# A hybrid of spectral block, attention and mixture of experts: a new order of SyncE's weight loads and row copies, and the first layer's small loads divided between two queues

### What is the reference?

```python
x = conv_block(x)                   # fft2, two complex block layers (8 blocks of 24), softshrink, irfft2, + x
t = to_tokens(x)                    # 4 images x 256 tokens, 192 channels
t = t + attention(layernorm(t))     # 12 heads of 16, qkv and output projections with biases
t = t + experts(layernorm(t))       # a shared expert, and 2 of 16 experts per token (192 -> 384 -> 192, silu)
out = from_tokens(t)
```

```python
o1r = relu(einsum('bhwni,nio->bhwno', xr, w1[0]) - einsum('bhwni,nio->bhwno', xi, w1[1]) + b1[0])
o1i = relu(einsum('bhwni,nio->bhwno', xi, w1[0]) + einsum('bhwni,nio->bhwno', xr, w1[1]) + b1[1])
o2r = einsum('bhwno,noi->bhwni', o1r, w2[0]) - einsum('bhwno,noi->bhwni', o1i, w2[1]) + b2[0]
o2i = einsum('bhwno,noi->bhwni', o1i, w2[0]) + einsum('bhwno,noi->bhwni', o1r, w2[1]) + b2[1]
```

### Which lines change?

SyncE's order of spreads and expert groups is new, and its explicit wait for all tokens is gone. In the first layer each of the two queues now loads half of the blocks of w1 and then half of those of w2; the bias b1 has a semaphore of its own; VectorE negates w1 ahead of the last of the four spectrum evictions. The number of copies in each queue stays the same.

```diff
         bank = [grid[:, i, :] for i in range(QUAD)] + [ctx.enter_context(nc.psum_tensor(f"bank{i}", [128, 512], F32)) for i in range(QUAD, 8)]
 
 
-        names = """idle_set folded_ready ld_fwd ld_const ld_w1 ld_w2 ld_res ld_attn ld_qkv ld_shared ld_gu ld_dn
+        names = """idle_set folded_ready ld_fwd ld_const ld_w1 ld_b1 ld_w2 ld_res ld_attn ld_qkv ld_shared ld_gu ld_dn
         zeroed w_zeroed w_spread filled eps_set negated
         spec_done spec_act spec_dve hid_done hid_ready y_done y_clipped y_ready img_done img_ready
         tok_done tok_ready tok_b_ready stats_ready mv_ready std_ready rstd_ready xhat_ready
@@ -407,15 +407,14 @@
             queue.dma_start(pix[:, b],
                             a["x"][b].rearrange("c h w -> (c h w)").rearrange("(k p c) -> p k c", k=2, p=128)).then_inc(ld_pix[b], 16)
 
-        def load_blocks(queue, dst, src, sem):
-
-            for k in range(2):
-                i, o = slice(BLK * k, BLK * k + BLK), slice(BLK * k, BLK * k + BLK)
-                im = slice(IM + BLK * k, IM + BLK * k + BLK)
-                block_k = src.rearrange("r (q k) i o -> k r i q o", k=2)[k]
-                for r in range(2):
-                    queue.dma_start(dst[i, :, r, o], block_k[r]).then_inc(sem, 16)
-                    queue.dma_start(dst[im, :, 1 - r, o], block_k[r]).then_inc(sem, 16)
+        def load_blocks(queue, dst, src, sem, k):
+
+            i, o = slice(BLK * k, BLK * k + BLK), slice(BLK * k, BLK * k + BLK)
+            im = slice(IM + BLK * k, IM + BLK * k + BLK)
+            block_k = src.rearrange("r (q k) i o -> k r i q o", k=2)[k]
+            for r in range(2):
+                queue.dma_start(dst[i, :, r, o], block_k[r]).then_inc(sem, 16)
+                queue.dma_start(dst[im, :, 1 - r, o], block_k[r]).then_inc(sem, 16)
 
 
         @block.sync
@@ -424,7 +423,8 @@
             for b in (1, 3):
                 load_pixels(sp, b)
             sp.wait_ge(S["zeroed"], 3)
-            load_blocks(sp, w2, a["w2"], S["ld_w2"])
+            load_blocks(sp, w1, a["w1"], S["ld_w1"], 1)
+            load_blocks(sp, w2, a["w2"], S["ld_w2"], 1)
 
             sp.dma_start(w2[GC:GC + 1, :, :, :], a["b2"].rearrange("r n o -> r (n o)").rearrange("r (q c) -> q r c", c=GC).unsqueeze(0)).then_inc(S["ld_w2"], 16)
             sp.dma_start(inv, a["tables_f32"][:, F_INV:F_IDENT].rearrange("p (k n) -> p k n", k=3)).then_inc(S["ld_const"], 16)
@@ -492,13 +492,12 @@
                     sp.dma_start(qk_sb[0:128:2, slot - (forms.stop - forms.start):slot, part, :],
                                  dense[64 * part:64 * part + 64, p % 2, forms, :]).then_inc(spread_qk[p % 2], 16)
 
+            load_down(*DN_GROUPS[0])
             spread_rows(0)
             load_gate_up(*GU_GROUPS[0])
-            load_down(*DN_GROUPS[0])
-            sp.wait_ge(S["tok_ready"], B)
-            load_down(*DN_GROUPS[1])
             spread_rows(1)
             spread_rows(2)
+            load_down(*DN_GROUPS[1])
             load_gate_up(*GU_GROUPS[1])
             spread_rows(3)
             load_gate_up(*GU_GROUPS[2])
@@ -641,17 +640,18 @@
                 load_pixels(act, b)
 
             act.wait_ge(S["zeroed"], 5)
-            load_blocks(act, w1, a["w1"], S["ld_w1"])
+            load_blocks(act, w1, a["w1"], S["ld_w1"], 0)
             with nc.allow_non_contiguous_dma(reason="a bias per channel"):
                 for r in range(2):
-                    act.dma_start(b1[IM * r:IM * r + GC, :], a["b1"][r].rearrange("n o -> (n o)").rearrange("(q p) -> p q", p=GC)).then_inc(S["ld_w1"], 16)
+                    act.dma_start(b1[IM * r:IM * r + GC, :], a["b1"][r].rearrange("n o -> (n o)").rearrange("(q p) -> p q", p=GC)).then_inc(S["ld_b1"], 16)
+            load_blocks(act, w2, a["w2"], S["ld_w2"], 0)
 
             for b in range(B):
                 act.wait_ge(S["spec_done"], 2 * b + 1)
                 act.activation(spec[:, 0:2, b * MODES:(b + 1) * MODES],
                                bank[2 * b][:, 0:2 * MODES].rearrange("p (q m) -> p q m", q=2), ACT.Copy).then_inc(S["spec_act"], 1)
 
-            act.wait_ge(S["ld_w1"], 10 * 16)
+            act.wait_ge(S["ld_b1"], 2 * 16)
             for v in range(2 * GROUPS):
                 bp, q = v // GROUPS, v % GROUPS
                 act.wait_ge(S["hid_done"], v + 1)
@@ -849,8 +849,9 @@
             for b in range(B):
                 if b + 2 < B:
                     fold(b + 2)
+                if b == B - 1:
+                    negate(w1, "ld_w1", 8)
                 spectrum_columns(b)
-            negate(w1, "ld_w1", 10)
             negate(w2, "ld_w2", 9)
 
             for u, (v, dst) in enumerate(spectrum_units()):
```

### What did one profiled run look like?

How to read it: one execution, slowest core, us unless ns; L and a number is a source line. 1 busy time by engine, 2 the same in 40 slices (tenths; PEclk the granted TensorE clock), 3 DMA queues, 4 the chain that set the end, 5 groups by cost and what they waited for, 6 DMA issues and landing times.

```text
span 240.3 us, 5837 instructions
## 1 busy us (share of the span) xinstructions
PE 223.8 (93%) x1997; PEld 143.7 (60%) x1997; DVE 150.7 (63%) x355; ACT 115.8 (48%) x207; POOL 76.6 (32%) x119
## 2 busy tenths in 40 slices
PE   8799899954999999999899999999999999998994
PEld 3788666623566667677574664556565555553383
DVE  3446876640588897878767866565656565654252
ACT  0570163540355354434645357575757575746361
POOL 7030052000000082183510344465656565613000
PEclk9999999985799999999999999999999999999999
DMA  7871425998175995900740011111121111211434
GB/s 174 212 179 12 119 70 124 258 359 254 25 202 140 281 252 168 288 17 20 232 133 0 15 51 37 50 50 49 49 49 49 49 49 49 52 33 35 131 135 131
DMA packets 28115, 27.53 MB, mean 115 GB/s; under 512 B 7804, under 2 KB 26940, under 8 KB 28092
## 3 DMA queue, kind: packets, MB, share of 16 engines
q1 hardware_dynamic: 23276, 21.15, 32.4%
q0 software_dynamic: 2304, 4.72, 7.0%
q10 hardware_dynamic: 2512, 1.35, 1.9%
HBM read 22.34 MB, written 3.44 MB: 107 GB/s over the span
## 4 chain that ended last, share of the span: by engine, by line
PE 77%; SPq 11%; DMA 3%; issue 3%; ACT 2%; DVE 2%; DVEq 0%
PE grid L1581 11%; PE bank L1607 9%; PE grid L1339 8%; PE grid L1588 7%; PE bank L1597 4%; PE bank L1374 3%; PE grid L1473 3%; PE grid L1309 3%; PE bank L1357 3%; SPq L438 3%; PE bank L1261 2%; PE bank L1309 2%; DMA main<-main 2%; PE bank L1324 2%; PE grid L1478 2%
## 5 line engine op out<-in xcount | busy, mean ns | idle before, releaser
L763 ACT ACTIVATE main<-down_all 128x576 f32 x42 | 28.6, 684 | 27.4 <-PE bank L1607 26.2
L1086 DVE COPY main<-main 128x1152 f32 x41 | 31.6, 783 | 15.3 <-issue 13.7
L729 ACT ACTIVATE main<-grid 128x1024 f32<-128x1024 f32 x24 | 24.5, 1024 | 26.9 <-PE grid L1339 26.9
L595 POOL DMA_INDIRECT main<-xhat_rows,main x21 | 26.1, 1244 | 24.5 <-DVE main L1048 11.7
L1309 PE MATMUL grid<-main 32*128 32x256 f32 x132 | 28.2, 411 | 5.8 <-DMA main<-main 5.8
L1581 PE MATMUL grid<-main 128*64 128x384 f32 x160 | 29.8, 488 | 0.3 <-DVE main L1070 0.3
L603 POOL DMA_INDIRECT pair_rows<-main x19 | 20.4, 1073 | 25.9 <-DVE main L1076 25.9
L1339 PE MATMUL grid<-main 32*128 32x256 f32 x192 | 26.1, 399 | 0.9 <-ACT main L729 0.8
L900 DVE TENSOR_REDUCE main<-grid 128x2 f32<-128x512 f32 x33 | 21.8, 686 | 5.9 <-PE grid L1309 5.1
L1607 PEld LDWEIGHTS bank<-main 128*64 128x64 f32 x228 | 16.2, 136 | 12.3 <-ACT main L763 9.6
L1607 PE MATMUL bank<-main 128*64 128x192 f32 x228 | 22.7, 333 | 0.1
(11 more groups left out here) (213 smaller groups left out, 404.7 us busy)
## 6 DMA issues: line engine op xcount, KB each, us to landing
down_all<-wd SPq DMA_DIRECT2D x4, 1152.0 KB, 11.2
main<-wg SPq DMA_DIRECT2D x4, 576.0 KB, 4.4
main<-wu SPq DMA_DIRECT2D x4, 576.0 KB, 6.4
main<-wg SPq DMA_DIRECT2D x4, 288.0 KB, 7.0
main<-wu SPq DMA_DIRECT2D x4, 288.0 KB, 7.8
main<-main SPq DMA_DIRECT2D x8, 128.0 KB, 2.5
main<-x SPq DMA_DIRECT2D x1, 768.0 KB, 6.5
main<-wg SPq DMA_DIRECT2D x2, 384.0 KB, 4.3
```

What stands on the lines that cost most here:

```text
L595: pool.indirect_dma_start(xg[:, t % 2, :], None, xhat_rows, bass.IndirectOffsetOnAxis(ap=slot_token[:, t:t + 1].bitcast(U32), axis=0)).the ...
L729: act.activation(probs[:, quad % 2, 2 * (n % 2):2 * (n % 2) + 2, :, :].rearrange("p h k n -> p h (k n)"), grid[:, score_banks(n), :], ACT. ...
L763: act.activation(w_dn[:, p, h, :], dn_e(expert(t, h)), ACT.Copy).then_inc(S["w_dn_ready"], 1)
L1086: vec.tensor_copy(w_gu[:, p, h, :], gu_e(expert(t, h))).then_inc(S["w_gu_ready"], 1)
```

### How long did it take before?

| | us |
|---|---|
| measured, median of 3 (range) | 241.62 (239.68 to 241.91) |
| the profiled execution, its own time | 242.12 |
| its span in the profile | 240.3 |

### Faster or slower?

Change in run time: -3.2%.

The kernel after takes 233.27 us in the median (232.28 to 234.71, 4 runs) against 241.47 us (4 runs) for the kernel before: ratio 0.968, 95% interval 0.960 to 0.976, so 8.2 us less. In a second comparison, on another set of runs, it took 232.83 us against 241.38 us, ratio 0.966 (0.963 to 0.968). Medians and ranges are of all executions, ratios only of those within 1.5% of a kernel's fastest. The profiled execution took 232.28 us for a span of 230.5 us, 9.8 us less than the profiled one of before.

What follows compares the result with a forecast made beforehand. Bound by TensorE running attention steps back to back, broken by one wait at step 3. 241.6 us less 9.2 gives 232.4, plus 0.4 for a small new wait: 232.8 us, range 230.8 to 236.0.

Steps and rivals of the forecast that it cites:

- The bottleneck and what the change does to it: Attention on TensorE: step 3 stands 5.81 us for the copy behind three expert groups in SyncE's queue; the change removes this.
- The low clock as part of the price: TensorE after the wait: a 256-column matmul shows 0.79 us instead of about 0.48; this goes with the stall.
- The undisturbed step: Attention step 3 on TensorE without the stall: about 3.2 us, from step 2's 2.35 us and four more projection matmuls.
- The size of the sum: Whole kernel: 12.43 - 3.2 = 9.2 us saved at step 3 reaches the end, giving 232.4 us before 0.4 is added.
- something new: Place not named: a small new wait, for which 0.4 us was added to the forecast time.
- When the copy would land: Copy of quads 3 and 4 after the change: lands by 47 us, some 3 us before TensorE wants it.
- What held the copy up before: SyncE's queue before: three expert groups and a wait stand ahead, so the copy is issued only at 45.43 us.
- The first layer: Divided small loads start TensorE perhaps 0.5 us earlier, but VectorE waits 2 us for bias loads; counted 0.
- The way to slower: Down group issued at 30.0 delays first copy to about 44, old stall stays: about 247 us; slower by over 1%: 0.02.

### Why was the prediction right?

The main cause: the two 128 KB copies that spread the projected rows of quads 3 and 4 ("the copy" below) stood in SyncE's queue behind 4.1 MB of expert weights, and TensorE waited 5.81 us for them at step 3 of the 24 steps of attention. With the new order of the queue alone the kernel took 233.13 us instead of 240.94 (ratio 0.966), all that the whole change brings; step 3 of attention takes 3.1 us instead of 12.4. With the divided small loads of the first layer alone it took 240.81 us.

- **The bottleneck and what the change does to it: right.** The prediction said that TensorE waits 5.81 us for this copy because a gate/up group and two down groups stand ahead of it, and that the wait ends when the down groups leave that place. The wait is gone in the trace, and putting either down group (1.18 MB) back ahead of the copy brings part of the price back: with the second one there the kernel took 235.26 us against 232.83, and with the first one there the trace has a stall of 1.30 us. The wait for all tokens, which the prediction counted with what stands ahead of the copy, cost nothing: its last signal came at 32.6 us, and SyncE came to it at 41.9.
- **The low clock as part of the price: right.** The prediction took the matmuls at the lower clock level after the wait as a consequence of the idle time. With the wait filled by 25 matmuls of no use the granted clock stayed at 1.00, the work between the wait and the next step took 2.93 us instead of 5.49, and the kernel was 1.8 us faster (1.1 to 2.5). The price of the stall adds up from the traces: 5.81 us of waiting, 2.56 of low clock and about 1.0 because the maxima matmuls no longer ran beside the scores (0.97 where that alone was lost) make 9.3, and step 3 became 9.36 us shorter. The Trainium skill's page "TensorE: Matmul & The Clock Gate", section "HAM oscillation — how this bites in real kernels", tells of matmuls that run at the lower clock after each wait for a DMA. The trace agrees: the granted clock was 0.50 from 54 to 62 us, and TensorE resumed at 57.08.
- **The undisturbed step: right in size, in part by luck.** Step 3 without the stall was put at 3.2 us, the 2.35 us of the step before and 0.85 for a projection more; it takes 3.07. But the step before also holds 16 matmuls (1.07 us) that step 3 lacks, and the projection with the two transposes ahead of it takes 1.88 us (50.95 to 52.83). The two errors nearly cancel. The step of the same make in the kernel before, two steps earlier, took 2.96 us (44.83 to 47.79).
- **The size of the sum: a little too large.** 9.2 us were expected from step 3, less 0.4 for something new. The two profiled executions differ by 9.8 us, but the medians by 8.2 and, in the second comparison, 8.6 us. The prediction took the stall of one trace for that of every execution. The stall varies: 4.51 us in the trace with the old order of the queue and the divided small loads, where step 3 took 11.13 us, so 8.0 us above 3.1. The traced execution of the kernel before was also one of the slower sort: its granted clock over the span was 0.979, as in 4 of 30 other executions of that kernel, while 25 had 0.984 to 0.986.
- **When the copy would land: right, with a little less to spare than told.** About 47 us was predicted, 3 us ahead of need. Its two parts are issued at 41.06 and 41.72, and from 47.4 to 48.6 the DMA engines moved nothing, so it was there by 47.4, about 2.4 us ahead of the first use at 49.88. The 1.18 MB of one more down group use that up: at the 278 to 374 GB/s of the full stretches they take an estimated 3.2 to 4.2 us.
- **What held the copy up before: half told.** The prediction had it issued at 45.43. That was its first part; SyncE stood 6.55 us in that issue, so the second part was issued at 52.02 and landed 5.01 us later, and this one TensorE waited for. With 2.95 MB of weights ahead (one down group put back) the first part's issue took 2.4 or 2.9 us, and with 1.77 MB the usual 0.6.
- **The first layer: its size missed, its effect right.** TensorE was to start 0.5 us earlier and the end to notice nothing. It starts 1.41 us earlier (8.88 instead of 10.29), since the negation of w1 moved into a gap of VectorE and half of w1's copies came from the other queue; VectorE then waits 3.18 us for the bias loads instead of 2.12 and is 0.34 us ahead. With this part alone the kernel is 0.4 us faster (0 to 0.9), which is not clearly apart from nothing.
- **The way to slower did not happen.** The prediction's strongest way to slower had the first down group land 11.2 us after its issue and hold back the first spread. That figure was the median of the kernel before, whose first two down groups left behind the 1.77 MB of the gate/up group. Issued at 29.69, with only the last loads of the shared expert ahead, the group was through by 36: the engines moved 278 GB/s from 32 to 36 and nothing from 36 to 38, and the first spread left at 36.83.
- **Why bytes ahead in one queue matter at all.** SyncE issues the copies of its queue in program order. The Trainium skill's page "DMA: Bandwidth & Descriptors", section "Queues, rings and completion order", has it that a copy is split over up to 16 DMA engines and that each of them takes a queue's descriptors in the order of its ring. The traces agree: the copy comes at 57.1 with 4.13 MB ahead of it, at 52.8 or 51.1 with 2.95 MB (the first or the second down group put back), and by 47.4 with 1.77 MB.

### What carries over to other kernels?

A small copy that an engine waits for should stand in the queue ahead of the bulk loads that are needed much later; where the queue must carry both, put a bulk load into a stretch in which the queue has nothing to issue, and at most as much ahead of each small copy as its slack allows (here 1.77 MB, with about 2.4 us to spare). Look at how long the issues last, too: one of 6.55 us where 0.6 is usual (as before the change) puts off everything behind it in the queue. Count a TensorE wait above its length: 5.81 us of waiting cost 9.4 us, since the overlap with the scores was lost and the matmuls after it ran at the lower clock. And take a transfer's landing time from copies that met the same load on the DMA engines, not from the median over the kernel.

### What did the runs show of the hardware that was not expected?

A stall as short as 1.30 us was followed by the lower clock too: with the first down group put back, TensorE went on at 52.84 at full clock, and from about 54.2 to 57.6 it was at the lower level (0.57 over 54 to 58) though TensorE was busy again. In the kernel before, the clock fell during the wait itself (0.66 from 52 to 54). So the dip can come after the idle time, on matmuls that waited for nothing. That order of events rests on one profiled execution, of 236.85 us. Of the three others of that kernel one had a granted clock of 0.986 (238.75 us) and two had 1.00 (233.35 and 234.71 us), so the same program ran with the dip and without it.

The issue of a copy can itself last long. With 1.77 MB of expert weights ahead in SyncE's queue the 128 KB copy took 0.61 us to issue, with 2.95 MB 2.43 us (the second down group put back) or 2.94 us (the first), and with 4.13 MB 6.55 us in the kernel before, where the down group just ahead of it had taken 3.48 us (6.11 and 5.01 us in two other traces with that order). What holds an issue up is not shown by these runs.
